# Two attention layers: when the heads' outputs are transposed back

**Trace summary.** The page is one execution under the profiler, slowest core; times in us unless marked ns, Lnnn a source line. Parts: engine busy times, 40 slices in busy tenths (PEclk is TensorE's granted clock), DMA queues, the critical chain, the costliest instruction groups (busy, mean ns, idle before and its releaser), DMA issues.

```text
span 2705.2 us, 62436 instructions
## 1 busy us (share of the span) xinstructions
PE 1989.1 (74%) x16390; PEld 1267.6 (47%) x16391; DVE 1722.7 (64%) x4608; ACT 1364.4 (50%) x2969; POOL 1269.4 (47%) x1712
## 2 busy tenths in 40 slices
PE   3677777777777639997688778888788888888420
PEld 2445454545454439996244444444444444444320
DVE  3566666666666532221788888888888888885223
ACT  1345454545444414443476666666676666776110
POOL 1144444444444431112256556665566656665235
PEclk6788889989888969998799999999999999999675
DMA  8122222222222122221221122212222122220344
GB/s 238 48 67 65 70 64 70 64 70 60 75 59 75 43 61 72 70 70 49 67 58 51 49 60 59 61 47 51 63 59 57 46 57 61 58 55 15 91 119 99
DMA packets 181387, 180.78 MB, mean 67 GB/s; under 512 B 31570, under 2 KB 151522, under 8 KB 181104
## 3 DMA queue, kind: packets, MB, share of 16 engines
q1 hardware_dynamic: 168816, 153.18, 20.5%
q0 software_dynamic: 12288, 24.42, 3.4%
HBM read 115.85 MB, written 62.42 MB: 66 GB/s over the span
## 4 chain that ended last, share of the span: by engine, by line
PE 34%; issue 20%; DVE 12%; POOL 10%; ACT 9%; DMA 7%; SPq 2%; ACTq 1%; DVEq 1%; POOLq 1%
PE OB L862 5%; PE CS L845 5%; PE CS L1034 5%; PE AB L823 4%; PE AB L1022 3%; ACT PT L709 3%; POOL xs L1695 2%; DMA GY<-ys,GI 2%; DVE MX L1347 2%; DMA parts_dram<-PARTS 1%; POOL RSTD L1577 1%; ACT PARTS L691 1%; POOL QK L1648 1%; POOL RES L1651 1%; DVE KM L1329 1%
## 5 line engine op out<-in xcount | busy, mean ns | idle before, releaser
L1347 DVE TENSOR_REDUCE MX<-AB 128x2 f32<-128x512 f32 (+1 forms) x1408 | 931.2, 681 | 311.8 <-PE AB L823 152.3
L709 ACT ACTIVATE PT<-CS 128x512 f32<-128x512 f32 x1408 | 758.9, 600 | 167.3 <-PE CS L845 127.2
L845 PE MATMUL CS<-QS,KM 128*128 128x256 bf16 (+1 forms) x3072 | 543.7, 271 | 32.3 <-ACT PT L709 29.6
L823 PE MATMUL AB<-KM,QS 96*128 96x512 bf16 x1024 | 403.9, 406 | 59.0 <-DVE MX L1347 39.3
L862 PE MATMUL OB<-PT,VB 128*32 128x256 f32 (+1 forms) x6144 | 386.9, 370 | 0.0
L845 PEld LDWEIGHTS CS<-QS,KM 128*128 128x128 bf16 x3072 | 280.5, 102 | 210.3 <-ACT PT L709 75.1
L862 PEld LDWEIGHTS OB<-PT,VB 128*32 128x32 f32 x6144 | 161.9, 109 | 157.7 <-issue 85.3
L1677 POOL TENSOR_TENSOR X<-X,YG 128x256 f32 (+1 forms) x64 | 53.9, 842 | 305.2 <-DVE YG L1316 305.2
L716 ACT ACTIVATE TOK<-MI 128x144 f32<-128x144 f32 x192 | 55.7, 290 | 272.7 <-PE MI L886 272.2
L823 PEld LDWEIGHTS AB<-KM,QS 96*128 96x128 bf16 x1024 | 102.7, 100 | 192.1 <-DVE MX L1347 135.2
L1658 POOL TENSOR_TENSOR RMS<-RMS,NHALF 128x32 f32<-128x32 f32 x32 | 174.3, 5448 | 5.4 <-POOL RMS L1656 5.0
(11 more groups left out here) (258 smaller groups left out, 3638.3 us busy)
## 6 DMA issues: line engine op xcount, KB each, us to landing
parts_dram<-PARTS SPq DMA_DIRECT2D x192, 128.0 KB, 2.0
QS<-parts_dram SPq DMA_DIRECT2D x384, 64.0 KB
MB<-mod_dram SPq DMA_DIRECT2D x64, 320.0 KB, 3.4
KU<-parts_dram SPq DMA_DIRECT2D x64, 192.0 KB
KM<-xs SPq DMA_DIRECT2D x71, 128.0 KB, 2.1
ys<-OT SPq DMA_DIRECT2D x71, 128.0 KB, 1.7
KU<-parts_dram SPq DMA_DIRECT2D x64, 128.0 KB
X<-in_L_attn_x SPq DMA_DIRECT2D x8, 512.0 KB, 7.2
```

What stands on the lines that cost most here:

```text
L709: nc.scalar.activation(PT[:, (2 * G + kb) % 4, g0 * w:g1 * w], CS[n % 3][:, :], ACT.Exp).then_inc(e_exp.sem, 1)
L823: mm(bank[:, :].rearrange("p (j t) -> p j t", j=2), QS[0:ROWS, o, c, q * P:q * P + P], KM[0:ROWS, o, j:j + 2, c, :], start=True, stop=True ...
L845: x = mm(CS[n % 3][:, g * w:g * w + w], KM[:, o, j, c, kb * P:kb * P + P], QS[:, o, c, T - w:T], start=(g == 0), stop=bool(L), skip_group_ ...
L1347: v.tensor_reduce(dst, src, AX.X, ALU.max).then_inc(e_amax.sem, 1)
```

**Timings so far.**

| what | us |
|---|---|
| time, median of 3 runs | 2707.37 (2706.62 to 2708.53) |
| the profiled execution: time, span | 2707.1, 2705.2 |
| PE (TensorE matmul) busy | 1989.1, 74% |
| DVE (VectorE) busy | 1722.7, 64% |
| ACT (ScalarE) busy | 1364.4, 50% |
| POOL (GpSimd) busy | 1269.4, 47% |
| transposes of OT, 768 | 148.0 |
| copies to TOK, 192 | 55.7 |

**Computes.**

```python
h = _layernorm(x) * (1 + ca) + sa
x = x + ga * _L0_attn_ref(h, ...)      # softmax(q k^T + mask) v, then @ Wo.T
h = _layernorm(x) * (1 + cb) + sb
x = x + gb * _L0_ffn_ref(h, ...)       # top 2 of 8 experts
...                                     # layer 1 in the same order:
# aw = attn_w[:, :, 0] - lam * attn_w[:, :, 1]; attn = aw @ v, RMS norm per head, @ Wo.T
# experts: top 1 of 8 with a capacity
```

**Modification.** One turn of the first layer (of two) and three of the second (of four) run in the step that makes the outputs, in slot 6 and in slots 4, 6 and 8; the last one stays at the beginning of the next step, in slot 0.

```diff
+        def turns(L):
+            return [4, 6, 8] if L else [6]
...
 # ScalarE, slot s of step i
-                        if s4 and s < GROUPS[L] // 4:
-                            tok(i - 1, 2 * s)
-                            if s == 0:
-                                tok(i - 1, 1)
+                        if s4 and s == 0:
+                            tok(i - 1, GROUPS[L] // 2 - 1)
...
-                        if s4 and s == 1 and L == 1:
-                            tok(i - 1, 3)
...
 # chores(i, ph, s), first of all
+                    if s3 and s in turns(L):
+                        tok(i, turns(L).index(s))
...
 # TensorE
-                    def turn_out(r):
+                    def turn_out(b, r):
                         bank_free()
-                        wait(pe, e_ot, L, i - 1, r + 1)
+                        wait(pe, e_ot, L, b, r + 1)
...
-                        uses(e_tok, i - 1, r + 1)
+                        uses(e_tok, b, r + 1)
...
-                        if s4 and s < GROUPS[L] // 4:
-                            turn_out(2 * s)
+                        if s4 and s == 0:
+                            turn_out(i - 1, GROUPS[L] // 2 - 1)
...
                             scores(i, ph, G, 1)
-                        if s4 and s < GROUPS[L] // 4:
-                            turn_out(2 * s + 1)
+                        if s3 and s in turns(L):
+                            turn_out(i, turns(L).index(s))
```

**After the run.** Run time went up by 5.7%.

The changed kernel takes 2860.86 us (2857.0 to 2861.81) against 2707.95 us, each the median of four executions, a ratio of 1.057 with a 95% interval of 1.0555 to 1.0585: slower by 153 us.

The account below looks back on a forecast made before the run. It took the second layer's beginning as bound by a VectorE, GpSimd and ScalarE chain, its middle by TensorE and ScalarE alternating. 61 us (second layer) plus 32 us (first) made 93 us slower: 2800 us, 8 times in 10 between 2720 and 2865.

Parts of the forecast that it names:

- The beginning gives nothing back: Second layer, start of a step: a 12 us chain without transposes sets the time, so removing three groups returns almost nothing.
- In the second layer three groups of 0.89 us are 2.7 us, of which small waits of TensorE absorb some, 1.9 left: Second layer, middle of a step: the moved groups land on the path, 32 times 1.9 us, 61 us slower.
- At slot 4 TensorE must await the end of the copy of OB to OT: Second layer, slot 4: TensorE awaits that copy, then transposes for 0.60 us; bank MI's next user awaits the TOK copy.
- In the first layer TensorE stands still for 1.26 us at slot 6, behind a unit that it used to run past: First layer, slot 6: 1.26 us standing still plus 0.60 us of transposes; 1.0 us of 1.9 taken, 32 us slower.
- The strongest way to the other side, ScalarE's waits for the transposes holding the beginning: Second layer, start of a step: each begins 1.5 us sooner while the middle hides the groups, 2660 us; chance of faster 0.11.

**Why the prediction was right in direction and range, and too low.**

The change moves groups of four TensorE transposes and their copy to TOK from the beginning of a step to the middle of the step before. It made the kernel slower, 2860.86 us against 2707.95; the prediction was 2800 us with 2720 to 2865. **The main cause is that the groups stand in the middle of the step, on the path from the projections to the step's end, and not that the beginning lost them**: with the moved groups left out altogether, the kernel took 2717.66 us. Over 25 steps of each layer, the pieces of a step that hold the moved groups grew by 98 us (2.70 us a step in the second layer, 1.21 in the first); the pieces in which TensorE has the lower clock for longer grew by 31 us. The sum had no term for the clock and too small ones for the groups, so it is partly luck that the time lies within the range, 4 us from its end.

- *The beginning gives nothing back: right.* From YG, VectorE's scaling of the attention's output at a step's end, to the transposes of the normalized input XN a step of the second layer takes 14.02 us on the average, with four groups in it before and one after. The chain there runs over VectorE and GpSimd.
- *In the second layer three groups of 0.89 us are 2.7 us, of which small waits of TensorE absorb some, 1.9 left: this step failed.* Nothing was absorbed: the pieces from the query projection to YG grew by 1.39 + 1.55 - 0.24 = 2.70 us a step. The layer grew by 94.4 us where 61 were forecast; beside the 2.70 us a step, 0.40 came with the lower clock, for which the sum had nothing. That 2.70 us is just three times 0.89 is partly chance: in slot 4 alone TensorE stands still for 0.54 and 0.52 us a step, ahead of the transposes and behind them. With the copies to TOK left out, 1.39 of the 2.70 us went; the other 1.31 are the transposes and, in slot 4, the wait for the copy of OB to OT.
- *At slot 4 TensorE must await the end of the copy of OB to OT: it does, but that is not the price as long as the copy to TOK follows.* With transposes of an old group in every moved place (the last one of the block before, long copied to OT), which wait for no fresh copy, the second layer took 1224.2 us instead of 1226.5. The copy to TOK comes behind two exponentials in ScalarE's order, and the next user of the bank MI waits for it either way: 0.52 us a step after the change, 1.28 with the old group.
- *In the first layer TensorE stands still for 1.26 us at slot 6, behind a unit that it used to run past: right, and the cost there.* It stood still for 1.27 us a step. The piece with slot 6 grew by 1.21 us a step, and the kernel with transposes of an old group has all of it back (7.58 us against 7.57 before); its first layer was 29.9 us shorter. The 0.60 us of transposes that the prediction set beside the wait cost nothing there. The estimate was 1.0 us a step; the layer grew by 1.75, the rest by the clock.
- *What the sum left out is TensorE's clock.* Between the transposes of XN and the value projection, TensorE was granted 1.2 GHz for 1.8 us of a first-layer step instead of 0.1, and that stretch took 7.81 us instead of 6.97; in the second layer, XN to queries took 0.40 us more. The Trainium skill, "TensorE: Matmul & The Clock Gate", section "What's actually happening", says that the low rate is the default and that activity releases it; the trace agrees in so far as the granted clock shows just the two levels. Over the 25 steps these pieces come to 21 and 10 us. In all six kernels measured here, the first-layer stretch took 6.93 us on the average in steps without the lower clock, and about 0.49 us more for each us of it. Why the lower clock falls there more often stays open: the emptied beginning alone does not explain it, as with TensorE's old transposes put back there (without copies) the mean clock rose from 0.866 to 0.894, but the lower clock in that stretch rose to 3.0 us a step, and the kernel took 2903.69 us, longer still. The clock stays the smaller part.
- *The strongest way to the other side, ScalarE's waits for the transposes holding the beginning: did not happen.* Those waits fell from 272.2 to 116.4 us over the execution, and the beginning was no shorter: ScalarE waits for the normalization's inputs from GpSimd instead, 269.0 us ahead of XN where it was 137.4.

The account by layers, each over 31 steps: 54.3 us (the first) and 94.4 us (the second) of the span's 154.0.

**What to carry to other kernels.**

Work that already sits in idle time of an engine that is not on the path costs nothing, as here at the beginning of a step (14.02 us with four groups or one), and moving it "earlier" into a stretch where TensorE and ScalarE wait on each other can make all of it cost (2.70 us a step for three groups). Price a moved group by its whole round trip: the wait for its input right behind the producer, its own work, and the copy that frees a shared bank, at the place that this copy has in the other engine's order. Where TensorE's program puts a fresh input ahead of work that is ready, that work stands still with it (1.27 us a step in the first layer): give such a consumer some distance from its producer. Transposes of an old group cost nothing at that place; the right group, moved further back, was not tried.

**What the runs showed of the hardware that was not expected.**

More granted clock was not less time: with transposes added to the changed kernel, at the beginning of a step, the mean rose from 0.866 to 0.894, while the kernel took 43 us longer. A low clock in a stretch that TensorE does not hold up cost nothing (second layer, beginning of a step, moved groups left out: 6.7 us a step at 1.2 GHz against 3.1 before, and 1132.5 us against 1132.1); in the first layer, on the path between the transposes of XN and the value projection, 2.0 us of it instead of 0.1 went with 0.93 us a step in the same kernel, and each us of it added about 0.49 us in the six kernels measured.
